# The local-attention layers: where a pass ends and the next one begins

## The chip, the cores and the metric

One core of a Trainium2 chip runs the whole program. Its engines are TensorE (PE, with PEld for its weight loads), VectorE (DVE), ScalarE (ACT), GpSimd (POOL) and SyncE (SP), which issues the DMAs. The metric is the device time of one execution in microseconds (us), the median of several runs. One further execution was taken by the hardware profiler.

## The reference

x has 4 batches of 1024 tokens with 256 features. Four blocks follow each other, each adding to x: a cross-attention to a context, a routed feed-forward of eight experts, a second cross-attention, and the block this change touches, two layers (DEPTH = 2) of local attention with a gated feed-forward. Cut to what matters, that block is

```python
for l in range(2):
    h = shift_token(x)                       # second half of the features comes from the token before
    q, k, v = split(h @ wqkv[l])             # 8 heads of 64
    q, k = l2norm(q) * qs, l2norm(k) * ks
    q, k = rotary_xpos(q, k)
    o = local_attention(q, k, v)             # windows of 128 tokens, each sees itself and the one before
    x = x + o @ wo[l]
    h = layernorm(shift_token(x)) * lg + lb
    a, g = split(h @ w1[l] + b1[l])          # 682 each
    x = x + (a * gelu(g)) @ w2[l] + b2[l]
return x
```

The first `x` of this block is itself `x + block(layernorm(x))`: the layers work on a normalized copy, and the copy from before is added at the end.

## The kernel before, in words

The function `local_layers` (from line 1809 of the profile) runs these layers. There are 8 passes: a hardware loop `Fori` over the 4 batches on every engine, and inside it the two layers written out. One pass is one layer of one batch: 8 tiles of 128 tokens (n), each worked in two units of four heads (g = 2n, 2n+1), then the feed-forward in two quarters q = 0, 1 of 512 tokens. The order of the work on each engine is written out by hand; engines meet only at semaphores. `at(signal, n)` waits for the n-th event of a signal in this pass; while `at_pass[0] = i + 1` is set, the same calls mean the next pass.

The steps of one tile in the attention, by engine:

- `query_key(n, m)` (PE, L2174): queries (m = 0) and keys (m = 1) into the PSUM tile QK, four instructions of 512 columns each. `squares(n)` (ACT, L2414) squares them, `sum_squares(n)` (DVE, L2554, L2555) sums by head, `inverse_norms(n)` (POOL, L2097) takes the power -0.5, `rotate(n)` (DVE, L2559, L2563) multiplies by the turns and sets QK free, `rotated(n)` (DVE, L2617) adds the two halves into RQ, `scale_k(n)` (DVE, L2569) scales the keys.
- `turn_qk(n)` (PE, L2195) transposes RQ into the PSUM tiles T[0] and T[1]; ACT copies them to QT and KT (L2422, L2424). `values(n)` (PE, L2186) makes V, which ACT keeps (L2418).
- `scores(g)` (PE, L2209) into SC; `mask_max(g)` (DVE, L2634) masks and takes the row minimum; `exp(g)` (ACT, L2430); `inverse(g)` (DVE, L2641); `turn_e(g)` (PE, L2228), copies to ET (ACT, L2441); `times_v(g)` (PE, L2243, L2247) into OB; `head_out(g)` (DVE, L2648).
- `project(n)` (PE, L2256) and `x1_out(n)` (DVE, L2653) add to x. Three DMAs bring the shifted rows to H; `h_parts`, `h_whole`, `normalize(n)` (DVE, L2666 to L2675) make the layer norm; `turn_x(n)` (PE, L2267) and `keep_x(n)` (ACT, L2454) make HN, which the feed-forward reads.

The feed-forward of a quarter has six chunks: `gate_value(q, ch)` (PE, L2290, the last narrow chunk L2285) into QK and SC in turn, Gelu on ACT (L2492), `gated(q, ch)` on DVE (L2688, L2681). Then four `down(q, s)` (PE, L2300, 12 instructions each) into T[0] and T[1], and `x2_out(q, p)` (DVE, L2694) adds two tiles to x.

What stands around the places of the change: 

- The first gate chunk of a pass follows the whole attention: `turn_e(U - 1)`, `gate_value(0, 0)`, `project(N - 2)`, `times_v(U - 1)`, `gate_value(0, 1)`, `project(N - 1)`. In the seventh tile (n = 6) PE has no `query_key` left to do.
- In the first quarter, at chunk 3, DVE adds b2 to x (L2753, two instructions); in the second layer it also adds the kept copy XR there (L2751) and takes the statistics of the next batch (`x_stats`, L2525, L2530), all before `gated(0, 4)`.
- At the end of a pass PE does `query_key(0, ...)` of the next pass, then the four `down` of the last quarter, with `turn_x2(2)` between them in the first layer (transposes of the new x for the next layer, L2143; ACT keeps them in XTA, L2389, L2390), and `turn_x2(3)` behind them. DVE does `first_tile()` (squares, turns and sum of tile 0 of the next pass) ahead of the last two `x2_out`.
- The next pass then begins on PE with `values(0)`, `turn_qk(0)`, `query_key(1, 0)`, `scores(0)`, `query_key(1, 1)`, `scores(1)`; on DVE with `scale_k(0)` (in the first layer only; else it was done before), `mask_max(0)`, `sum_squares(1)`, `rotate(1)`; on ACT with a one-element Exp that loads its table (L2462), `keep_v(0)`, `keep_qk(0)`, `squares(1)`, `exp(0)`.
- SP waits for the last `down` (w2_done) and then loads w1, w2 and small tables of the next layer (L2004 to L2012), and in the second layer it stores the last two pairs of result tiles behind that (L2062).

A boundary between passes is called inner where the second layer follows the first within a turn of the batch loop (four of them), and outer where the batch loop turns (three). Ahead of the loop a prologue loads, normalizes and turns the first batch (PE L2152 to L2160, DVE from L2572).

Of the kernel before, what the change touches and what calls it, by code (L numbers as in the profile page):

```python
# [1808 lines left out]
def local_layers(nc, c, w, scratch, out):  # L1809
# [32 lines left out]
    with ExitStack() as es:  # L1842
# [147 lines left out]
        with nc.Block() as block:  # L1990
# [79 lines left out]
            def _(gp):  # L2070
# [13 lines left out]
                for j in range(4):  # L2084
# [4 lines left out]
                    gp.tensor_tensor(rs[:, 1, pair], rs[:, 0, pair], mhalf[:, 0:2], ALU.pow).then_inc(first_rstd, 1)  # L2089
                gp.sem_inc(pool_sum, 1)  # L2090
                gp.sem_inc(rs_ready.sem, 1)

                def layer(i, then):
                    def inverse_norms(n):

                        gp.wait_ge(ss_ready.sem, ss_ready.now(i, n))
                        gp.tensor_tensor(rn[:, n % 2, :, :].rearrange("p h a -> p (h a)"), ssm[:], mhalf[:], ALU.pow).then_inc(rn_ready.sem, 1)  # L2097

# [15 lines left out]
                    inverse_norms(0)  # L2114
                    inverse_norms(1)
                    for n in range(N):
# [4 lines left out]
                        if n + 2 < N:  # L2121
                            inverse_norms(n + 2)
                    inverse_deviation(N - 2)
                    inverse_deviation(N - 1)
                    if then is not None:
                        inverse_deviations(then)

# [5 lines left out]
            def _(pe):  # L2133
# [17 lines left out]

                turn_xs(0, 0)  # L2152
                pe.wait_ge(first_w, 16)
                pe.wait_ge(xa_kept.sem, xa_kept.now(0, 0))
                for m in range(2):
                    for k in range(DC):
                        ins = pe.matmul(QK[:, m * 512:(m + 1) * 512], XTA[:, k, 0:P], wqkv[:, k, m * INNER:(m + 1) * INNER], start=(k == 0), stop=(k == DC - 1))
                ins.then_inc(qk_done.sem, 1)
                for j in range(1, 4):
                    turn_xs(0, j)  # L2160
                with pe.Fori(0, BATCH) as b:
                    for l in range(DEPTH):
                        i = b * DEPTH + l
                        at_pass = [i]

                        def at(q, n):
                            pe.wait_ge(q.sem, q.now(at_pass[0], n))

                        def query_key(n, m):

                            if n and m == 0:
                                at(qk_read, n - 1)
                            for k in range(DC):
                                ins = pe.matmul(QK[:, m * 512:(m + 1) * 512], XTA[:, k, n * P:(n + 1) * P], wqkv[:, k, m * INNER:(m + 1) * INNER],  # L2174
                                                start=(k == 0), stop=(k == DC - 1))
                            if m:
                                ins.then_inc(qk_done.sem, 1)

                        def values(n):

                            if n > 3:
                                at(hn_ready, n - 4)
                            elif n:
                                at(v_kept, n - 1)
                            for k in range(DC):
                                ins = pe.matmul(VB[:], XTA[:, k, n * P:(n + 1) * P], wqkv[:, k, 2 * INNER:3 * INNER], start=(k == 0), stop=(k == DC - 1))  # L2186
                            ins.then_inc(v_done.sem, 1)

                        def turn_qk(n):
                            for m, (ready, kept, turned) in enumerate(((q_ready, ep_kept, q_turned), (k_ready, eo_kept, k_turned))):  # L2190
                                at(ready, n)
                                if n:
                                    at(kept, 2 * n - 2)
# [689 lines left out]
```

## Time and profile before

| | |
|---|---|
| median of 3 runs | 3178.43 us (3173.35 to 3179.14) |
| the profiled execution | 3179.36 us, span 3177.4 us, granted TensorE clock 0.963 |
| PE busy | 2939.0 us (92%) |
| DVE, ACT, POOL busy | 1746.3, 1470.3, 702.3 us |
| this block, from the end of the other blocks | from 1564 us to the end of the span |

In a timeline row the columns are start, duration, engine, line, operation, output <- input, count, and in brackets the idle time of that engine just before, with what ended it. Rows of several instructions give the time from the first start to the last end. "issue" means that the engine waited for nothing that the profile shows.

### The profile page before, as it was taken

What the parts mean: (1) busy time and instruction counts of PE and PEld (TensorE: products, weight loads), DVE (VectorE), ACT (ScalarE), POOL (GpSimd) and SP (SyncE); (2) the same over time, 40 slices, a digit from 0 to 9 for tenths busy, and PEclk for the clock granted to TensorE, in tenths of its full rate; (3) what the DMA queues carried; (4) which work ended last, traced back from release to release, by engine and by line L of the source; (5) the groups of instructions that cost most, each with busy time, mean ns of one, the idle gap of its engine ahead of it and who ended that gap; (6) DMA issues with size and microseconds to landing.
All of it is one profiled execution on the core that took longest, in us unless ns stands there. A gap on an engine that the chain in (4) does not pass through costs nothing.

```text
span 3177.4 us, 53882 instructions
## 1 busy us (share of the span) xinstructions
PE 2939.0 (92%) x18120; PEld 1940.0 (61%) x18121; DVE 1746.3 (55%) x4990; ACT 1470.3 (46%) x4048; POOL 702.3 (22%) x894
## 2 busy tenths in 40 slices
PE   8979999996999979999789999899989999899997
PEld 4557777774565657777556565565655656566564
DVE  5546666663222237777665464645646456474563
ACT  5546666661111116666455362544625446264451
POOL 5511221111000014333032131322313223131220
PEclk9989999998999989999899999999999999999998
DMA  4482322221000011110211001111011110201102
GB/s 131 124 263 63 99 90 68 84 78 37 22 21 23 20 50 33 41 40 26 94 22 52 30 11 39 55 50 31 10 58 37 50 32 9 67 27 50 32 11 73
DMA packets 154229, 171.17 MB, mean 54 GB/s; under 512 B 34081, under 2 KB 142933, under 8 KB 149749
## 3 DMA queue, kind: packets, MB, share of 16 engines
q1 hardware_dynamic: 149173, 149.38, 15.7%
q0 software_dynamic: 4800, 18.49, 1.7%
q8 instruction: 146, 2.39, 0.3%
q14 instruction: 110, 0.90, 0.1%
HBM read 104.72 MB, written 54.71 MB: 50 GB/s over the span
## 4 chain that ended last, share of the span: by engine, by line
PE 29%; DVE 12%; issue 6%; ACT 4%; DMA 0%; DVEq 0%; POOL 0%; SPq 0%; ACTq 0%; POOLq 0%
PE s_T L2300 5%; PE s_QK L2290 4%; PE s_SC L2290 3%; PE s_QK L2174 3%; DVE s_SBE L2634 3%; ACT s_SBE L2430 2%; PE s_T L2256 2%; PE s_OB L2243 2%; PE s_SC L2209 2%; PE s_VB L2186 2%; PE s_T L2228 2%; DVE s_ss L2554 2%; DVE s_M L2563 1%; DVE s_RQ L2617 1%; DVE s_M L2559 1%
## 5 line engine op out<-in xcount | busy, mean ns | idle before, releaser
L2634 DVE CUSTOM_DVE_ANT_0 s_SBE<-s_SC,s_mask,s_rn 128x256 f32<-128x256 f32 (+1 forms) x512 | 208.1, 461 | 197.9 <-issue 185.8
L2430 ACT ACTIVATE s_SBE<-s_SBE,s_nm 128x256 f32<-128x256 f32 (+1 forms) x512 | 248.2, 490 | 85.1 <-DVE s_nm L2634 85.1
L2097 POOL TENSOR_TENSOR s_rn<-s_ssm,s_mhalf 128x16 f32<-128x16 f32 x64 | 185.8, 2903 | 433.6 <-DVE s_ssm L2555 433.6
L2174 PE MATMUL s_QK<-s_wqkv,s_XTA 128*128 128x512 f32 x512 | 258.4, 632 | 11.8 <-DVE s_M L2563 11.8
L1688 ACT ACTIVATE s_E<-s_SC,s_mn 128x154 f32<-128x154 f32 x512 | 194.3, 392 | 137.8 <-DVE s_mn L1735 137.8
L1246 PE MATMUL s_A<-gate_up,s_XT 128*128 x560 | 254.8, 598 | 2.8 <-ACT s_XT L1299 2.8
L943 ACT ACTIVATE s_E<-s_E,s_pm 128x1178 f32<-128x1178 f32 x128 | 162.4, 1270 | 45.8 <-DVE s_pm L1069 45.8
L838 PE MATMUL s_T<-ident,s_E 128*128 128x128 f32 (+1 forms) x1280 | 178.4, 278 | 1.4 <-ACT s_E L943 1.1
L1305 ACT ACTIVATE s_SG<-s_A 128x512 f32<-128x512 f32 x70 | 41.8, 597 | 296.2 <-PE s_A L1246 296.1
L838 PEld LDWEIGHTS s_T<-ident,s_E 128*128 128x128 f32 (+1 forms) x1280 | 135.9, 137 | 61.5 <-ACT s_E L943 49.8
L1246 PEld LDWEIGHTS s_A<-gate_up,s_XT 128*128 128x128 f32 x560 | 106.1, 192 | 109.0 <-issue 106.2
L2290 PE MATMUL s_QK<-s_HN,s_w 128*128 128x512 f32 x384 | 172.7, 592 | 0.0
L1316 DVE COPY s_HT<-s_T 128x512 f32<-128x512 f32 x70 | 48.4, 692 | 222.8 <-PE s_T L1261 222.8
L2209 PE MATMUL s_SC<-s_KT,s_QT 64*128 64x256 f32 (+1 forms) x1024 | 139.9, 392 | 28.3 <-ACT s_KT L2424 28.3
L933 ACT COPY s_ET<-s_T 128x512 f32<-128x512 f32 x256 | 137.5, 589 | 46.9 <-PE s_T L838 46.8
L2447 ACT COPY s_RB<-s_OB 128x256 f32<-128x256 f32 x128 | 47.6, 372 | 238.8 <-PE s_OB L2247 238.8
L2104 POOL TENSOR_TENSOR s_RD<-s_rden,s_ones 128x256 f32<-128x256 f32 x128 | 121.1, 946 | 164.8 <-DVE s_rden L2641 164.8
L2300 PE MATMUL s_T<-s_w,s_SBE 128*128 128x256 f32 x640 | 154.7, 391 | 0.0
L2209 PEld LDWEIGHTS s_SC<-s_KT,s_QT 64*128 64x128 f32 x1024 | 86.5, 188 | 107.6 <-issue 97.4
L2228 PE MATMUL s_T<-ident,s_SBE 128*128 128x128 f32 x960 | 132.4, 282 | 20.4 <-ACT s_SBE L2430 20.4
L1749 DVE COPY s_EM<-s_T 128x384 f32<-128x384 f32 (+1 forms) x256 | 142.8, 570 | 11.3 <-PE s_T L1609 11.3
L2174 PEld LDWEIGHTS s_QK<-s_wqkv,s_XTA 128*128 128x128 f32 x512 | 93.1, 200 | 89.8 <-issue 74.2
(318 smaller groups left out, 6444.5 us busy)
## 6 DMA issues: line engine op xcount, KB each, us to landing
scratch_regions<-s_zero SPq DMA_DIRECT2D x32, 516.0 KB, 5.6
s_w<-in_w SPq DMA_DIRECT2D x9, 1368.0 KB
s_wqkv<-in_wqkv SPq DMA_DIRECT2D x8, 1536.0 KB, 7.0
s_X<-in_x SPq DMA_DIRECT2D x64, 128.0 KB, 2.6
gate_up<-in_gate_up SPq DMA_DIRECT2D x8, 1024.0 KB, 19.1
scratch_x<-s_X SPq DMA_DIRECT2D x64, 128.0 KB, 2.1
s_wo<-in_wo SPq DMA_DIRECT2D x9, 512.0 KB, 7.3
s_X<-scratch_regions SPq DMA_DIRECT2D x35, 129.0 KB, 2.0
```

Source lines behind the costliest of these rows:

```text
L838: ins = pe.transpose(T[n % 2][0:rows, at * P:(at + 1) * P], E[:, j % 2, r, k * P:k * P + rows], ident[:])
L943: a.activation(E[:, j % 2, r, :], E[:, j % 2, r, :], ACT.Exp, scale=-1.0, bias=pm[:, j % 2, r, 2:3], accum_out=den[:, j % 2, r:r + 1]).the ...
L1246: ins = pe.matmul(A[u % 2][:, n, :], XT[:, s % 2, k, :], GU[:, bass.ds(groups[s], 1), (e * DC + k) * 2 + n, :].rearrange("p a n -> p (a n) ...
L1688: a.activation(E[:, g % 2, k, i * NCTX:(i + 1) * NCTX], SC[g % 2][:, k, i * NCTX:(i + 1) * NCTX], ACT.Exp, scale=-1.0, bias=mn[:, g % 2, 2 ...
L2097: gp.tensor_tensor(rn[:, n % 2, :, :].rearrange("p h a -> p (h a)"), ssm[:], mhalf[:], ALU.pow).then_inc(rn_ready.sem, 1)
L2174: ins = pe.matmul(QK[:, m * 512:(m + 1) * 512], XTA[:, k, n * P:(n + 1) * P], wqkv[:, k, m * INNER:(m + 1) * INNER], start=(k == 0), stop= ...
L2209: ins = pe.matmul(SC[:, first:r * 512 + (h // 2 + 1) * 2 * P], QT[rows, pair, :], KT[rows, pair, max(n, 1):n + 2, :].rearrange("p a n -> p ...
L2228: ins = pe.transpose(T[m][:, h * P:(h + 1) * P], E[:, g % 2, h, m * P:(m + 1) * P], ident[:])
L2290: ins = pe.matmul(a[:, m * 512:m * 512 + GW], w1[:, k, 1 - m, ch * P:(ch + 1) * P], HN[:, k, q * GW:(q + 1) * GW], start=(k == 0), stop=(k ...
L2300: ins = pe.matmul(T[s // 2][:, s % 2 * D:(s % 2 + 1) * D], (U_last if ch == WIDE else U_wide[:, ch, :])[:, s * P:(s + 1) * P], w2[:, ch, : ...
L2430: ins = a.activation(E[:, g % 2, h, keys], SM[:, g % 2, h, keys], ACT.Exp, scale=-1.0, bias=nm[:, g, h:h + 1], accum_out=den[:, g, h:h + 1])
L2634: ins = v.tensor_tensor_reduce(SM[:, g % 2, h, skip:], SC[:, h % 2 * 512 + h // 2 * 2 * P + skip:h % 2 * 512 + (h // 2 + 1) * 2 * P], mask ...
```

## The change

The work between two passes, the place of the first gate chunk, and the place of two DVE steps are changed.

- End of a pass on PE: after the second `down` of the last quarter come `values(0)`, both `query_key(1, ...)` and `turn_q(0)` of the next pass; after the third comes `turn_k(0)`, then in the first layer `turn_x2(2)`. The third and fourth `down` write to OB instead of T[1], and the last `x2_out` reads OB.
- The next pass begins with `scores(0)`, then in the second layer `turn_x2(3)`, then `query_key(2, 0)`, `scores(1)`. `turn_qk` is split into `turn_q` and `turn_k`.
- DVE: before the last `x2_out` it now does `scale_k(0)` in both layers, `sum_squares(1)` and `rotate(1)`. ACT: the table load, `keep_v(0)`, `squares(1)`, `keep_q(0)`, `keep_k(0)` and, in the first layer, `keep_x2(2)` stand at the end of a pass. POOL: `inverse_norms` of tiles 0 and 1 likewise.
- Tile 6: `turn_x(3)` ahead of `turn_q(7)`, `keep_x(3)` ahead of `exp(13)`, and `gate_value(0, 0)` between `turn_k(7)` and `scores(14)`.
- First quarter on DVE: the addition of b2 moves from chunk 3 to chunk 4 (behind `normalize(7)`), `x_stats` from chunk 3 to chunk 5; the addition of XR stays at chunk 3.
- The prologue does `values(0)`, `query_key(1, ...)`, `turn_q(0)`, `turn_k(0)` and the DVE and ACT steps that go with them, and the last pass does them too, for a pass that does not come.

```diff
 # PE
+                        if l:
+                            turn_x2(b, 2 * NG - 1)
+                        query_key(2, 0)
                         for n in range(N):
                             scores(2 * n + 1)
...
-                            if n + 2 < N:
+                            if n and n + 2 < N:
                                 query_key(n + 2, 0)
+                            if n + 2 == N:
+                                turn_x(n - 3)
                             if n + 1 < N:
-                                turn_qk(n + 1)
-                            if n > 2:
+                                turn_q(n + 1)
+                                turn_k(n + 1)
+                            if n > 2 and n + 2 != N:
                                 turn_x(n - 3)
                             if n + 2 < N:
                                 query_key(n + 2, 1)
+                            elif n + 2 == N:
+                                at(b_loaded, 4 + W2_LOADS)
+                                gate_value(0, 0)
...
-                        at(b_loaded, 4 + W2_LOADS)
-                        gate_value(0, 0)
                         project(N - 2)
...
                             for s in range(S):
                                 down(q, s)
-                                if q == NG - 1 and s == 2 and l == 0:
-                                    turn_x2(2 * NG - 2)
-                        if l == 0:
-                            turn_x2(2 * NG - 1)
+                                if s == 1:
...
+                                    values(0)
+                                    query_key(1, 0)
+                                    query_key(1, 1)
...
+                                    at(x2_ready, 2 * NG - 2)
...
+                                    turn_q(0)
+                                if s == 2:
+                                    at(x2_ready, 2 * NG - 3)
...
+                                    turn_k(0)
+                                    if l == 0:
+                                        at(v_kept, 0)
+                                        turn_x2(b, 2 * NG - 2)
 # ACT, end of a pass
+                        a.activation(warmed[:], ident[:, 0:1], ACT.Exp)
                         at_pass[0] = i + 1
                         squares(0)
+                        keep_v(0)
+                        squares(1)
+                        keep_q(0)
+                        keep_k(0)
                         if l == 0:
-                            keep_x2(2 * NG - 2)
-                            keep_x2(2 * NG - 1)
+                            keep_x2(b, 2 * NG - 2)
 # DVE
-                        if l == 0:
-                            scale_k(0)
                         mask_max(0)
-                        sum_squares(1)
-                        rotate(1)
...
+                                if q == 0 and ch == 4:
                                     for k in range(NG):
                                         step(v.tensor_tensor(X[:, k * S:(k + 1) * S, :], ... b2 ..., ALU.add))
-                                if l + 1 == DEPTH and q == 0 and ch == 3:
+                                if l + 1 == DEPTH and q == 0 and ch == 5:
                                     v.wait_ge(xs_loaded.sem, xs_loaded.now(b + 1, 0))
                                     x_stats(b + 1)
...
                             for p in range(2):
-                                if ahead and (p == 0 or l == 0):
+                                if ahead:
                                     at_pass[0] = i + 1
-                                    first_tile() if p == 0 else scale_k(0)
+                                    if p == 0:
+                                        first_tile()
+                                    else:
+                                        scale_k(0)
+                                        sum_squares(1)
+                                        rotate(1)
                                     at_pass[0] = i
                                 x2_out(q, p)
```

## Rows read from the trace of the kernel before

**Rows 1.** The page: busy time of each engine, share of the span, instructions.
```profile
PE 2939.0 (92%) x18120; PEld 1940.0 (61%) x18121; DVE 1746.3 (55%) x4990; ACT 1470.3 (46%) x4048; POOL 702.3 (22%) x894
```

**Rows 2.** Timeline, an inner boundary, from the end of the last products to the third tile.
```profile
2178.89 0.69 DVE L2694 TENSOR_TENSOR s_X<-s_T,s_X 128x512 f32<-128x512 f32 x1 [3.53 <-PE s_T L2300]
...
2180.68 0.38 ACT L2390 COPY s_XTA<-s_VB 128x256 f32<-128x256 f32 x1
...
2181.20 1.96 PE L2186 MATMUL s_VB<-s_wqkv,s_XTA 128*128 128x512 f32 x4 [0.83 <-ACT s_XTA L2390]
...
2182.99 1.04 PE L2195 MATMUL s_T<-ident,s_RQ 128*128 128x128 f32 x8
...
2186.45 0.35 DVE L2634 CUSTOM_DVE_ANT_0 s_SBE<-s_SC,s_mask,s_rn 128x128 f32<-128x128 f32 x1 [6.86 <-issue]
...
2189.26 0.39 ACT L2430 ACTIVATE s_SBE<-s_SBE,s_nm 128x128 f32<-128x128 f32 x1
...
2193.07 0.17 DVE L2641 RECIPROCAL s_rden<-s_den 128x4 f32<-128x4 f32 x1
...
2197.82 0.57 ACT L2424 COPY s_KT<-s_T 128x512 f32<-128x512 f32 x1
...
2199.40 1.13 PE L2209 MATMUL s_SC<-s_KT,s_QT 64*128 64x256 f32 x8
```

**Rows 3.** Timeline, two outer boundaries (from 1984 us and from 2769 us).
```profile
1984.93 0.69 DVE L2694 TENSOR_TENSOR s_XR<-s_T,s_X 128x512 f32<-128x512 f32 x1 [3.69 <-PE s_T L2300]
...
1989.24 0.69 DVE L2569 TENSOR_TENSOR s_RQ<-s_RQ,s_rn 128x512 f32<-128x512 f32 x1 [3.62 <-issue]
...
2002.57 0.17 DVE L2641 RECIPROCAL s_rden<-s_den 128x4 f32<-128x4 f32 x1
...
2769.96 0.69 DVE L2694 TENSOR_TENSOR s_XR<-s_T,s_X 128x512 f32<-128x512 f32 x1 [3.69 <-PE s_T L2300]
...
2786.03 0.17 DVE L2641 RECIPROCAL s_rden<-s_den 128x4 f32<-128x4 f32 x1
```

**Rows 4.** One line, L2569: the idle time of DVE ahead of it.
```profile
  issue: 11.0, 3
```

**Rows 5.** Busy time by stretch; PEclk is the granted clock (1.00 is 2.4 GHz).
```profile
1990.00:1992.00 2.00, 2.00 (x6) 1.48 (x7) 0.00 (x0) 0.59 (x1) 0.00 (x0) 0.50 0.82 193
2286.00:2288.00 2.00, 2.00 (x19) 1.67 (x18) 1.81 (x12) 0.21 (x1) 0.17 (x1) 0.55 0.00 0
```

**Rows 6.** Timeline, tile 6 and the end of the attention.
```profile
2282.35 0.38 PE L2267 MATMUL s_VB<-ident,s_H 128*128 128x128 f32 x2
...
2284.76 1.14 PE L2209 MATMUL s_SC<-s_KT,s_QT 64*128 64x256 f32 x8 [2.02 <-ACT s_KT L2424]
...
2290.29 0.51 ACT L2430 ACTIVATE s_SBE<-s_SBE,s_nm 128x256 f32<-128x256 f32 x1
...
2300.17 3.60 PE L2290 MATMUL s_QK<-s_HN,s_w 128*128 128x512 f32 x8
...
2303.61 1.89 PE L2256 MATMUL s_T<-s_wo,s_OT 128*128 128x256 f32 x8
```

**Rows 7.** Timeline, second layer, first quarter, from chunk 3 to the products.
```profile
2320.82 2.48 DVE L2751 TENSOR_TENSOR s_X<-s_X,s_XR 128x1024 f32<-128x1024 f32 x2
...
2323.34 2.48 DVE L2753 TENSOR_TENSOR s_X<-s_X,s_b 128x1024 f32<-128x1024 f32 x2
...
2329.28 0.72 DVE L2688 SCALAR_TENSOR_TENSOR s_SBE<-s_QK,s_b,s_GE 128x512 f32<-128x512 f32 x1
...
2330.37 0.69 PE L2267 MATMUL s_VB<-ident,s_H 128*128 128x128 f32 x2 [5.87 <-DVE s_H L2675]
...
2335.01 2.32 PE L2300 MATMUL s_T<-s_w,s_SBE 128*128 128x256 f32 x10
```

**Rows 8.** Timeline, the end of the run: the loads that wait for the last products.
```profile
3162.50 0.36 SPq L2004 DMA_DIRECT2D s_w<-in_w  x1
```

**Rows 9.** Timeline, the first tile of the first pass.
```profile
1609.37 0.17 DVE L2641 RECIPROCAL s_rden<-s_den 128x4 f32<-128x4 f32 x1
```

More of the change, by code:

```diff
@@ L2150, in turn_xs, with at, query_key @@
                     turn_pair(XS, 2 * j, xa_turned)
+                at_pass = [0]
+                def at(q, n):
+                    pe.wait_ge(q.sem, q.now(at_pass[0], n))
+                def query_key(n, m):
+                    if n and m == 0:
+                        at(qk_read, n - 1)
+                    for k in range(DC):
+                        ins = pe.matmul(QK[:, m * 512:(m + 1) * 512], XTA[:, k, n * P:(n + 1) * P], wqkv[:, k, m * INNER:(m + 1) * INNER],
+                                        start=(k == 0), stop=(k == DC - 1))
+                    if m:
+                        ins.then_inc(qk_done.sem, 1)
@@ new lines, in values, with turn_rows @@
+                def values(n):
+                    if n > 3:
+                        at(hn_ready, n - 4)
+                    elif n > 1:
+                        at(v_kept, n - 1)
+                    for k in range(DC):
+                        ins = pe.matmul(VB[:], XTA[:, k, n * P:(n + 1) * P], wqkv[:, k, 2 * INNER:3 * INNER], start=(k == 0), stop=(k == DC - 1))
+                    ins.then_inc(v_done.sem, 1)
+                def turn_rows(n, m, done):
+                    for k in range(IC):
+                        ins = pe.transpose(T[m][:, k * P:(k + 1) * P], RQ[:, m, k * P:(k + 1) * P], ident[:])
+                    ins.then_inc(done.sem, 1)
@@ new lines, in project, with turn_x @@
+                def project(n):
+                    at(ot_ready, 2 * n + 1)
+                    at(ep_kept, min(2 * n + 3, U - 1))
+                    if n == N - 1:
+                        at(x1_ready, N - 2)
+                    for k in range(IC):
+                        ins = pe.matmul(T[0][:, 0:D], OT[:, n % 2, k, :], wo[:, k, :], start=(k == 0), stop=(k == IC - 1))
+                    ins.then_inc(y_done.sem, 1)
+                def turn_x(n):
+                    at(h_normed, n)
+                    if n + 3 < N:
+                        at(v_kept, n + 3)
+                    else:
+                        at(hn_ready, n - 1)
+                    for k in range(DC):
+                        ins = pe.transpose(VB[:, k * P:(k + 1) * P], H[:, n % HR, k * P:(k + 1) * P], ident[:])
+                    ins.then_inc(x1_turned.sem, 1)
@@ L2163, in _ @@
                         i = b * DEPTH + l
[L2164 to L2193, printed above, removed]
-                                for k in range(IC):
-                                    ins = pe.transpose(T[m][:, k * P:(k + 1) * P], RQ[:, m, k * P:(k + 1) * P], ident[:])
-                                ins.then_inc(turned.sem, 1)
@@ L2402, in _ @@
+                keep_xs(0, 2)
+                keep_xs(0, 3)
                 with a.Fori(0, BATCH) as b:
```

435 lines of the change are left out of this document (234 added, 201 removed).

## The prediction

> **What bounds the kernel now.** I read the page first: TensorE is busy 92% of the span [rows 1], yet parts of that are matmuls at half clock, so the share alone does not say what a hidden microsecond is worth. Then I read the timeline of one pass from its last products to the next pass's last products, because the changed block repeats: 8 passes, and 4 inner and 3 outer boundaries between them. Three kinds of place have TensorE waiting, and the change touches all three. (1) The boundary: after the last product the engines hand one tile from one to the other. From the start of the last `x2_out` to the first reciprocal, `inverse(0)`, 14.2 us pass at an inner boundary (2193.07 - 2178.89) [rows 2], 17.6 and 16.1 us at two outer ones [rows 3]. (2) Tile 6 of the attention, where TensorE has no `query_key` left: it idles 2.02 us before `scores(14)` [rows 6]. (3) The first quarter of the second layer: TensorE idles 5.87 us until VectorE has normalized tile 7 [rows 7]. After each of these idles the granted clock falls to 0.50, that is 1.2 GHz, for some us [rows 5], so a wait costs more than its length.
>
> **The change, part by part.** The sum is made against the profiled execution: 3179.36 us, of which 3177.4 are span; it is 0.9 us above the median of 3178.43.
>
> *A. First gate chunk into tile 6.* The chunk is 8 instructions; the next group starts 3.44 us after it (2303.61 - 2300.17) [rows 6]. In its new place it needs `hn_ready(3)`: `turn_x(3)`, at 2282.35 before [rows 6], loses the eight transposes of `turn_qk(7)` ahead of it (1.0 us, as in [rows 2]) and ends near 2281.7; two copies of 0.4 on ScalarE follow (by L2390, [rows 2]), so the chunk runs from about 2282.6 to 2286.1 and `scores(14)` starts 1.3 us later than its 2284.76 [rows 6]. That delay has to be caught before `exp(14)`, which started at 2290.29 [rows 6]. It is: the idle of 2.02 us is filled, so TensorE keeps its clock, and what follows `scores(14)` (`times_v(12)`, `turn_e(13)`), which ran at 0.55 of the clock in 2286 to 2288 [rows 5], runs at full clock and ends no later. `mask_max(14)` starts near 2287.2 and takes at most twice the 1.2 us of the half-width one of [rows 2], so it ends by 2289.6, still before 2290.29. At the end of the attention `project(6)` then follows `turn_e(15)` but for ScalarE's copy of the first half: at most 0.57 (by L2424, [rows 2]), I take 0.35 since the second half is still being turned meanwhile. So 3.44 - 0.35 = 3.1 us a pass, 8 x 3.1 = 24.8 us. Bounds: 1.8 a pass if the 1.3 us is not caught, 3.44 if the copy hides too.
>
> *B. b2 and `x_stats` later on VectorE (second layer only).* Before, VectorE does XR, b2 and `x_stats` in one stretch from 2320.82 to 2329.3, and only then `gated(0, 4)` and `normalize(7)`; TensorE waits, and its first product runs at half clock, so that the second one starts at 2335.01 [rows 7]. After: XR ends at 2323.30, `gated(0, 4)` 0.72, `normalize(7)` 0.4 (2330.37 - 2329.28 - 0.72), so `turn_x(7)` goes at about 2324.5 instead of 2330.37; b2 takes 2.48 to 2326.9, `gated(0, 5)` 0.75 to 2327.7. The first product does its ten instructions of chunks 0 to 4 meanwhile and waits 0.7 us for the last; the second starts near 2328.2: 6.8 us earlier, 4 x 6.8 = 27.2 us. `x_stats` (3.4 us) is late next, in front of `x2_out(0, 0)`, which is needed only by the first product of the second quarter, three products of 2.6 and six chunks of up to 3.44 us on [rows 6, 7]: nothing. In the first layer b2 ends before the products need its chunk, before and after: nothing. Bounds: 5.0 (the wait of 5.87 less a wait for `gated(0, 5)`, no clock gain) to 7.2.
>
> *C. The boundary.* Added between the last four products: `values(0)` 1.8 us (2182.99 - 2181.20), `query_key(1)` 3.4 (the eight instructions have the shape of the gate chunk), eight transposes 0.9 [rows 2, 6]. That is 6.0 us by which the last product is later. ScalarE's and VectorE's shares (`squares(1)` to `rotate(1)`, some 5 us) run beside the third and fourth product, and end before the last `x2_out` is due.
> Inner boundary, what is left after it: `x2_out` 0.69, turn and copies to 2181.06, so 2.2 us in all (2181.06 - 2178.89), beside which `mask_max(0)` (four instructions at 0.27, 1.2 us) is hidden, and then `exp(0)`, four instructions at 0.39 with their read-outs, 1.7 us [rows 2]. `inverse(0)` then comes 4.0 us after `x2_out` instead of 14.2: 14.2 - 4.0 - 6.0 = 4.2 us.
> From there to `scores(2)` took 6.33 us, while KT, on which it depends, was there after 5.32 [rows 2]: `query_key(2, 0)` stood in between and no longer does. Of the 0.9 I take 0.6, since TensorE now has short gaps there and may fall to the lower clock for part of `query_key(2, 1)`. Inner: 4 x 4.8 = 19.2 us.
> Outer boundary: VectorE stands idle 3.62 us behind `x2_out` with nothing that it waits for, three times 11.0 us in all, which is the turn of the batch loop [rows 3, 4]. Before, `scale_k(0)` came after it; now `mask_max(0)` does, so the turn stays on the path: 0.69 + 3.62 + 1.2 + 1.7 = 7.2 us to `inverse(0)`. Gains 17.6 - 7.2 - 6.0 = 4.4 twice and 16.1 - 13.2 = 2.9 once, with 0.6 each: 13.5 us. C is 32.7. Bounds: inner 1.5 to 5.2, outer 1 to 8.6 (turn hidden).
>
> The Trainium skill speaks on this turn. Advanced Engine Details and Errata, section Sequencer Loop, says that the sequencer pushes engine instructions into a queue, where they wait for their semaphores, and reads on; the jump would then be made while `x2_out` still waits for the last product (3.69 us, [rows 3]) and cost nothing, which makes 3 x 3.6 us more of gain. The row disagrees: the 3.62 us stand behind `x2_out`. The Trainium skill's Runtime: NRT & Kernel Launch, section Instruction fetch mechanics, has the other reading, that a taken branch waits for a fetch of its target. I go by the row.
>
> *D. The end.* Nothing follows the last pass, but its products carry the 6.0 us of work for a pass that does not come; SP's loads start at the last product (3162.50) [rows 8] and the stores stand behind them, so the whole tail is 6.0 us later. Loss 6.0 us, fixed. At the other boundaries these loads are also 6 us later; they are first wanted in the fourth tile, over 40 us on.
>
> *E. The prologue.* The moved steps go into gaps while VectorE waits for the first statistics. `inverse(0)` of the first pass is at 1609.37 [rows 9]; going through VectorE's new order with the same durations I get 1607.2 to 1607.8, and 0.6 to 0.9 at `scores(2)`. Gain 2.5, bounds -2 to 4.
>
> Sum: 24.8 + 27.2 + 32.7 - 6.0 + 2.5 = 81.2; 3179.4 - 81.2 = 3098.
>
> **Rivals.**
> R1, the gate chunk is not caught: the 1.3 us of `scores(14)` reaches `exp(14)`. 8 x 1.3 = 10 less: 3108. For it: VectorE's `mask_max(14)` may then end only 0.7 us before `exp(14)`. Against: the recovered clock.
> R2, the loop turn is hidden behind the longer tail: 3 x 3.6 more: 3087. It is what the Trainium skill's Sequencer Loop section would give. For it: VectorE does wait 3.69 us ahead of `x2_out`, long enough for a jump [rows 3]. Against: the same wait stood there before, and the 3.62 us still came behind it.
> R3, the boundary gives little: sparse work after the last product leaves TensorE at 1.2 GHz through the first tile, as after the outer boundary now [rows 5], and each boundary keeps only about 1.5 us: 7 x 1.5 instead of 32.7, so 3120.
> R4, `x_stats` does not leave the path: it now stands before `x2_out(0, 0)` and the second quarter's norms, and the wait goes there. B falls to nothing: 3125. For it: VectorE took 8.5 us for the three steps at one stretch (2320.82 to 2329.28) [rows 7]. Against: over 20 us of room, of which it needs 4. It is also how the change would not do what it says.
> R5, slower: the sparse TensorE work after each last product leaves its clock at 1.2 GHz through the whole second tile. A tile lasts 14.2 us (2284.76 - 2199.40 over six tiles, [rows 2, 6]), and TensorE is busy nearly all of it, as in the whole span [rows 1], so at half clock it takes up to 14.2 us more: 7 x 14.2 = 99 lost against 81 won, 3197. It decides from 0.8 of a tile at each boundary on. For it: the fall after each idle [rows 5]. Against: after the 5.87 us idle the clock is back 4.6 us after TensorE takes up work, since the ten instructions from 2335.01 need 2.32 us, full speed [rows 7].
>
> **How the numbers follow.** Forecast 3098, chance 0.57 (own range 3088 to 3105); R1 0.11, R2 0.09, R3 0.13, R4 0.06, R5 0.03, no visible change 0.01. What a measurement of this kernel can tell from no change is about 0.2%, 6 us. All but R5 and the last are faster by far more. The range 3076 to 3126 has R1 to R4 inside, and at its lower end A and C at their upper bounds together (8 x 0.3 + 4 x 0.4 + 3 x 3.8 = 15.4, and 1.6 each for B and E). Faster 0.96, same 0.01, slower 0.03.
>
> **What would show it.** A: `scores(14)` at full clock behind the gate chunk, `exp(14)` at the same distance from `turn_e(12)` as before. B: `turn_x(7)` without a wait in the second layer, and the products at full clock. C: 4 us (inner) and 7.2 us (outer) from the last `x2_out` to `inverse(0)`, a 3.6 us idle of VectorE ahead of the outer `mask_max(0)`. D: the last loads 6 us after the products' old place. Wrong would be: a wait at `gate_value(0, 0)` for HN, a wait of a product for `x2_ready`, or a granted clock of 0.50 in the second tile.

## The result, and the profile after

The changed kernel takes 3100.49 us (median of 4 runs, 3099.44 to 3102.63) against 3176.76 for the kernel before (median of 4, 3173.35 to 3179.14): ratio 0.9762, 95% interval 0.9745 to 0.9778. The forecast was 3098, range 3076 to 3126. The profiled execution took 3100.69 us, 3098.9 of them span, so 78.5 us of span went (3177.4 - 3098.9), where the sum had 81.2; between the medians it is 76.3 us.

TensorE's line of the page is shorter by 24.5 us of busy time with 20 instructions more, so part of the gain is work that no longer runs at half clock [rows 1].

```profile
PE 2914.5 (94%) x18140; PEld 1919.1 (62%) x18141; DVE 1750.9 (56%) x4996; ACT 1470.1 (47%) x4052; POOL 704.2 (23%) x896
```

The timeline of an inner boundary answers to [rows 2] (start, us, engine, line, operation, tiles, idle before it and its releaser). `x2_out` is now L2770, `mask_max` L2710, `exp` L2473, `inverse` L2717, `scores` L2212.

```profile
2157.20 0.71 PE L2212 MATMUL s_SC<-s_KT,s_QT 64*128 64x128 f32 x8
2157.31 0.69 DVE L2770 TENSOR_TENSOR s_X<-s_OB,s_X 128x512 f32<-128x512 f32 x1 [1.69 <-PE s_OB L2309]
2157.97 0.35 DVE L2710 CUSTOM_DVE_ANT_0 s_SBE<-s_SC,s_mask,s_rn 128x128 f32<-128x128 f32 x1
...
2159.35 0.41 ACT L2473 ACTIVATE s_SBE<-s_SBE,s_nm 128x128 f32<-128x128 f32 x1
...
2161.03 0.18 DVE L2717 RECIPROCAL s_rden<-s_den 128x4 f32<-128x4 f32 x1 [1.89 <-ACT s_SBE L2473]
...
2166.55 1.13 PE L2212 MATMUL s_SC<-s_KT,s_QT 64*128 64x256 f32 x8 [0.77 <-ACT s_KT L2467]
```

`inverse(0)` comes 3.72 us after `x2_out` (2161.03 - 2157.31) instead of 14.2, and `mask_max(0)` has its scores before `x2_out` is through. At an outer boundary [rows 3] the same steps stand behind VectorE's jump:

```profile
1970.79 0.69 DVE L2770 TENSOR_TENSOR s_XR<-s_OB,s_X 128x512 f32<-128x512 f32 x1 [1.25 <-PE s_OB L2309]
1971.01 0.71 PE L2212 MATMUL s_SC<-s_KT,s_QT 64*128 64x128 f32 x8 [0.26 <-issue]
...
1975.42 0.06 DVE L2707 MEMSET s_fence<- 128x1 f32 x1 [3.94 <-issue]
...
1978.35 0.18 DVE L2717 RECIPROCAL s_rden<-s_den 128x4 f32<-128x4 f32 x1 [1.72 <-ACT s_SBE L2473]
...
1984.08 1.13 PE L2212 MATMUL s_SC<-s_KT,s_QT 64*128 64x256 f32 x8
```

It is 7.56 us from `x2_out` to `inverse(0)`, 3.94 of them VectorE idle with its scores long there. The idle ahead of that line (L2707, the `memset` that opens `mask_max`) adds up to 11.8 us, where L2569 had 11.0 [rows 4]:

```profile
  issue: 11.8, 3
```

The jump itself has records too, of VectorE's sequencer, the part that reads the instructions (line of the loop, DVEq for the sequencer, operation, count, ns, first and last start). The branch starts at 1970.88, just after `x2_out` has started and while it still runs; the sequencer's next instruction starts at 1975.16, 4.28 us later.

```profile
L2672 DVEq COMPARE_BRANCH  x1: 73/73/73, 1970.9 to 1970.9; - x1
L2672 DVEq FUSED_REGOPS  x1: 80/80/80, 1975.2 to 1975.2; - x1
```

Busy time by stretch (PE, PEld, DVE, ACT, POOL, then granted clock, DMA share, GB/s): behind the jump (first two lines) TensorE runs at 0.50, that is 1.2 GHz, as in [rows 5]. Behind the `inverse(0)` of an inner boundary it had 0.68 before (third line, from the kernel before, [rows 2]) and has 1.00 now, that is 2.4 GHz (fourth); behind `scores(14)` in tile 6 it had 0.55 [rows 5] and has 1.00 now (fifth).

```profile
1977.00:1979.00 2.00, 1.46 (x11) 1.19 (x10) 0.65 (x2) 1.32 (x8) 0.39 (x1) 0.50 0.61 189
1980.00:1982.00 2.00, 2.00 (x9) 1.70 (x9) 1.86 (x10) 0.28 (x2) 0.21 (x1) 0.50 0.70 217
...
2193.00:2196.00 3.00, 2.79 (x5) 1.08 (x6) 2.97 (x10) 0.00 (x0) 1.88 (x2) 0.68 0.00 0
...
2161.00:2163.00 2.00, 1.38 (x12) 0.84 (x8) 1.93 (x3) 0.59 (x2) 1.52 (x1) 1.00 0.85 288
2254.50:2256.50 2.00, 2.00 (x26) 1.83 (x25) 2.00 (x13) 0.58 (x2) 0.14 (x1) 1.00 0.03 8
```

Tile 6 and the end of the attention [rows 6], the gate chunk being L2293, `project` L2259:

```profile
2248.05 0.38 PE L2270 MATMUL s_VB<-ident,s_H 128*128 128x128 f32 x2
...
2249.69 3.67 PE L2293 MATMUL s_QK<-s_HN,s_w 128*128 128x512 f32 x8
...
2253.29 1.13 PE L2212 MATMUL s_SC<-s_KT,s_QT 64*128 64x256 f32 x8
...
2257.25 0.52 ACT L2473 ACTIVATE s_SBE<-s_SBE,s_nm 128x256 f32<-128x256 f32 x1
...
2267.69 1.97 PE L2259 MATMUL s_T<-s_wo,s_OT 128*128 128x256 f32 x8 [0.44 <-ACT s_ET L2484]
```

The idle ahead of `scores(14)` is gone, and at the end of the attention 0.44 us of wait stands where the chunk was. The second layer's first quarter [rows 7], with XR L2822, `gated` L2764 and L2757, `normalize` L2751, b2 L2825, `turn_x` L2270, products L2309:

```profile
2284.97 2.49 DVE L2822 TENSOR_TENSOR s_X<-s_X,s_XR 128x1024 f32<-128x1024 f32 x2
...
2287.67 0.75 DVE L2764 SCALAR_TENSOR_TENSOR s_SBE<-s_QK,s_b,s_GE 128x512 f32<-128x512 f32 x1 [0.21 <-DVE s_X L2822]
2288.34 0.40 DVE L2751 TENSOR_SCALAR s_H<-s_H,s_hmv,s_hrs 128x256 f32<-128x256 f32 x1
2288.66 2.48 DVE L2825 TENSOR_TENSOR s_X<-s_X,s_b 128x1024 f32<-128x1024 f32 x2
2288.80 0.44 PE L2270 MATMUL s_VB<-ident,s_H 128*128 128x128 f32 x2
...
2292.06 0.70 PE L2309 MATMUL s_T<-s_w,s_U_last 128*128 128x256 f32 x2 [0.66 <-DVE s_U_last L2757]
```

`turn_x(7)` waits no more, and the first product waits 0.66 us for `gated(0, 5)`. The end [rows 8]: the weights' loads are issued before the last stores.

```profile
3083.68 0.36 SPq L2004 DMA_DIRECT2D s_w<-in_w  x1
3083.69 0.69 DVE L2770 TENSOR_TENSOR s_XR<-s_OB,s_X 128x512 f32<-128x512 f32 x1 [1.25 <-PE s_OB L2309]
...
3092.30 1.05 SPq L2062 DMA_DIRECT2D y<-s_XR  x2
```

### The profile page after: what moved, and what is told of

Read it like the earlier page. It is cut to its first block and busy times, and to the rows that moved or that the text cites. A ratio compares the mean times of both kernels' runs of the same rounds, so it can differ in the third digit from the quotient of the medians.

```text
span 3098.9 us, 53976 instructions
## 1 busy us (share of the span) xinstructions
PE 2914.5 (94%) x18140; PEld 1919.1 (62%) x18141; DVE 1750.9 (56%) x4996; ACT 1470.1 (47%) x4052; POOL 704.2 (23%) x896
## 5 line engine op out<-in xcount | busy, mean ns | idle before, releaser
L2710 DVE CUSTOM_DVE_ANT_0 s_SBE<-s_SC,s_mask,s_rn 128x256 f32<-128x256 f32 (+1 forms) x512 | 208.0, 460 | 153.0 <-issue 153.0
L2473 ACT ACTIVATE s_SBE<-s_SBE,s_nm 128x256 f32<-128x256 f32 (+1 forms) x512 | 248.3, 490 | 86.7 <-DVE s_nm L2710 86.5
L2293 PE MATMUL s_QK<-s_HN,s_w 128*128 128x512 f32 x384 | 173.3, 594 | 0.3
L2212 PE MATMUL s_SC<-s_KT,s_QT 64*128 64x256 f32 (+1 forms) x1024 | 139.7, 392 | 25.8 <-ACT s_KT L2467 15.9
L2212 PEld LDWEIGHTS s_SC<-s_KT,s_QT 64*128 64x128 f32 x1024 | 86.7, 188 | 106.2 <-issue 89.9
L1735 DVE TENSOR_REDUCE s_mn<-s_SC 128x4 f32<-128x616 f32 x128 | 102.3, 799 | 63.6 <-PE s_SC L1600 61.9
L2246 PE MATMUL s_OB<-s_ET,s_V 128*64 128x128 f32 x1920 | 133.1, 279 | 4.4 <-ACT s_ET L2484 4.4
## 6 DMA issues: line engine op xcount, KB each, us to landing
gate_up<-in_gate_up SPq DMA_DIRECT2D x8, 1024.0 KB, 19.2
```

The lines of the kernel that those rows point to most:

```text
L2212: ins = pe.matmul(SC[:, first:r * 512 + (h // 2 + 1) * 2 * P], QT[rows, pair, :], KT[rows, pair, max(n, 1):n + 2, :].rearrange("p a n -> p ...
L2246: pe.matmul(OB[r * HDL:(r + 1) * HDL, k * P:(k + 1) * P], V[:, n + m, head * HDL:(head + 1) * HDL], ET[:, g % 2, m, 2 * k + r, :], start=( ...
L2293: ins = pe.matmul(a[:, m * 512:m * 512 + GW], w1[:, k, 1 - m, ch * P:(ch + 1) * P], HN[:, k, q * GW:(q + 1) * GW], start=(k == 0), stop=(k ...
L2473: ins = a.activation(E[:, g % 2, h, keys], SM[:, g % 2, h, keys], ACT.Exp, scale=-1.0, bias=nm[:, g, h:h + 1], accum_out=den[:, g, h:h + 1])
L2710: ins = v.tensor_tensor_reduce(SM[:, g % 2, h, skip:], SC[:, h % 2 * 512 + h // 2 * 2 * P + skip:h % 2 * 512 + (h // 2 + 1) * 2 * P], mask ...
```

## The experiments

Ten kernels, each timed against the kernel before (two_v has one execution alone), which had medians of 3171 to 3172 us in these comparisons. Kernels of different comparisons are therefore set against each other by their ratios and by the spans of their profiled executions (changed kernel: 0.9762, 3098.9).

**A undone (no_gate).** 

> The changed kernel with part A alone undone: the first gate chunk stands behind the attention again. Theory (A is an addition that the other parts do not touch): the trace of the changed kernel gives 3.2 us a pass from scores(2) to turn_x(7), of which 0.4 is given back before the first products, so 2.8 x 8 = 22 us come back: 3123. Upper reading (the whole chunk of 3.44 us was hidden): 3100.5 + 27.5 = 3128. Rival R1 of the prediction (the delay of scores(14) reaches exp(14)): only 1.8 a pass, 3115. Rival (the idle that the chunk filled is now filled by the overlapped boundary's work anyway): under 8 us, below 3109.

```diff
-                            elif n + 2 == N:
-                                at(b_loaded, 4 + W2_LOADS)
-                                gate_value(0, 0)
...
+                        at(b_loaded, 4 + W2_LOADS)
+                        gate_value(0, 0)
                         project(N - 2)
```

3119.87 us, ratio 0.983 (0.981 to 0.985), span 3122.3: 23.4 us more span, or 0.0068 x 3172 = 22 by the ratios. `turn_x(3)` and `keep_x(3)` go back with the chunk. A is worth what the trace of the changed kernel gives. Its size varies, though: from `scores(2)` to `turn_x(7)` the eight passes lose 1.5 to 4.3 us, and the four runs spread over 8.5 us (3115.55 to 3124.08) where those of the changed kernel spread over 3.2. The timeline of the profiled execution shows a variation of this kind from pass to pass: behind the same idle, `scores(14)` takes 2.08 us in one pass and 1.13 in another, with a granted clock of 0.50 (2078.5 to 2080.5) and 1.00 (2642.5 to 2644.5). That the runs differ for the same reason is not shown, since one execution was traced.

```profile
2077.46 2.08 PE L2212 MATMUL s_SC<-s_KT,s_QT 64*128 64x256 f32 x8 [2.02 <-ACT s_KT L2464]
...
2641.40 1.13 PE L2212 MATMUL s_SC<-s_KT,s_QT 64*128 64x256 f32 x8 [2.01 <-ACT s_KT L2464]
```

**B undone (no_b2).** 

> The changed kernel with part B alone undone: b2 and x_stats back behind the XR addition at chunk 3. Theory (VectorE's stretch of 8.5 us holds up gated(0, 4), normalize(7) and the first product in the second layer): 6.8 x 4 = 27 us back in the second layers, while the first layers win the 0.4 us that their first product now waits for gated(0, 5), 4 x 0.4 = 1.6: 3100.5 + 25.6 = 3126. Rival (b2 and x_stats have only gone to another wait, ahead of the second quarter, so that moving them back costs little): under 10 us, below 3110. Lower reading (the wait but no clock gain): 4 x 5.0 - 1.6 = 18, 3119.

```diff
-                                if q == 0 and ch == 4:
+                                if q == 0 and ch == 3:
                                     for k in range(NG):
...
-                                if l + 1 == DEPTH and q == 0 and ch == 5:
+                                if l + 1 == DEPTH and q == 0 and ch == 3:
```

3125.37 us, ratio 0.9851 (0.9832 to 0.9869), span 3124.5, 25.6 more, which is the theory's number (28 by the ratios). The wait comes back in all four second layers, which lose 6.3 to 7.8 us each from `scores(2)` to the second `x2_out`; one of them:

```profile
2300.51 0.69 PE L2270 MATMUL s_VB<-ident,s_H 128*128 128x128 f32 x2 [5.86 <-DVE s_H L2751]
```

In the first layer the products start 0.41 us sooner (10.84 instead of 11.25 us from `turn_x(7)` to the second `x2_out`), but `turn_x(7)` comes 0.26 later, so three of the four passes win 0.15, not the 0.4 expected, and one wins nothing. No run moves b2 or `x_stats` alone in the second layer, so B is shown as one step.

**The old boundary with A and B (old_boundary).** 

> The kernel before with parts A and B alone: the old boundary, end and prologue. Theory (the parts add): 22.4 + 25.6 = 48 us faster than before, 3129, so that C, D and E together are worth 28 us. Rival (the parts lean on one another, and the boundary's overlap is worth what it is only with A and B, or the other way round): more than 8 us from 3129 to either side.

Its diff against the kernel before is A's and B's alone, as in the change. 3125.19 us, ratio 0.9849 (0.9831 to 0.9868), span 3125.7: A and B bring 51.7 us of span together (theory 48), C, D and E 26.8 (28). By the ratios it is 48 and 28. The parts add within 4 us. The largest piece of span that does not stands at the old outer boundaries and is the clock there: from the last `x2_out` to `scores(2)` the three take 66.7 us here and 71.3 before (2.3 us of it go again in the first pass). TensorE, idle for 3.01 us here and for 2.94 before, falls to half clock in one and not in the other (first the kernel before, then this one, the 5 us with `query_key(1, 0)` in both):

```profile
1990.00:1995.00 5.00, 5.00 (x12) 2.46 (x14) 0.00 (x0) 0.59 (x1) 0.00 (x0) 0.50 0.66 178
```

```profile
1979.00:1984.00 5.00, 4.49 (x20) 2.27 (x20) 1.62 (x10) 0.58 (x1) 0.00 (x0) 1.00 0.67 180
```

**VectorE's loop written out (unrolled_v).** 

> The changed kernel with the batch loop of VectorE alone written out, four bodies one behind the other and no jump; the other engines keep their loops. Theory 1 (the jump is what costs the 3.6 us behind the last x2_out at the three outer boundaries): from x2_out to inverse(0) 3.7 to 4.2 us instead of 7.5, 3 x 3.5 = 10 us less, 3090. Theory 2 (the wait is for code that has to be fetched, jump or not, since each body is far longer than what an engine holds): still 7.5 us, 3100. Theory 3 (VectorE's jump is hidden already and ScalarE's, of 1.6 us before, ends last): 5 to 6 us, 3 x 2 = 6 less, 3094.

```diff
-                with v.Fori(0, BATCH) as b:
+                for b in range(BATCH):
```

3083.55 us, ratio 0.972 (0.9702 to 0.9739), span 3081.1. From `x2_out` to `inverse(0)` 4.05, 3.77 and 4.11 us instead of 7.56, 7.65 and 7.47:

```profile
1968.76 0.69 DVE L2770 TENSOR_TENSOR s_XR<-s_OB,s_X 128x512 f32<-128x512 f32 x1 [1.25 <-PE s_OB L2309]
...
1969.95 0.06 DVE L2707 MEMSET s_fence<- 128x1 f32 x1
...
1972.81 0.18 DVE L2717 RECIPROCAL s_rden<-s_den 128x4 f32<-128x4 f32 x1 [1.71 <-ACT s_SBE L2473]
```

Theory 1: the jump costs, and the code behind it is no slower for being new code. It brought more than the 10 us expected, because `scores(2)` now comes 5.52 us after `inverse(0)` at the outer boundaries too (5.73 to 6.92 with the jump): the three boundaries gain 13.4 us (3.72 + 4.95 + 4.76), 10.7 of them ahead of `inverse(0)` and 2.7 behind it, where the granted clock is 1.00 now (1973 to 1978) instead of 0.50. The other 4 lie outside them: every pass is 0.2 to 0.4 us shorter elsewhere, the stage began 1.3 us earlier, and the end is 0.7 us shorter.

**Two bodies a turn (two_v).** 

> The changed kernel with VectorE's batch loop of two turns of two bodies each: one outer boundary keeps the jump, two have none, and all waits still compare with register values, as in the changed kernel. With all four bodies written out the three boundaries had 3.8 to 4.1 us from x2_out to inverse(0). Theory 1 (the jump costs): 7.5 us at the second outer boundary, 3.7 to 4.1 at the first and third. Theory 2 (what costs is not the jump but that waits are compared with registers which have to be worked out anew for each batch, and the written-out kernel had constants): 7.5 us or near it at all three. Time by theory 1: 3100.5 - 2 x 4.5 = 3092; by theory 2: 3100.

```diff
-                with v.Fori(0, BATCH) as b:
-                    for l in range(DEPTH):
+                with v.Fori(0, BATCH // 2) as two:
+                    for half in range(2):
+                        b = two * 2 + half
+                        for l in range(DEPTH):
```

3089.57 us, span 3087.7. 4.01, 7.59 and 4.25 us: the boundary that keeps the jump keeps the wait. These are `mask_max(0)` at the first and at the second:

```profile
1969.22 0.06 DVE L2709 MEMSET s_fence<- 128x1 f32 x1 [0.39 <-PE s_SC L2212]
...
2339.67 0.06 DVE L2709 MEMSET s_fence<- 128x1 f32 x1 [3.96 <-issue]
```

Theory 2, the register values, is out: the first and third boundary, which have registers and no jump, lose the wait.

**All five loops written out (unrolled).** 

> The changed kernel with the batch loops of all five engines written out. Theory (with VectorE's jump gone the other engines' jumps lie beside the last product and the last x2_out): the same as with VectorE's alone written out, 3083.5 within 3 us, 3.7 to 4.1 us from x2_out to inverse(0). Rival 1 (TensorE's or ScalarE's jump still adds to the first tile, where scores(2) comes 5.5 us after inverse(0)): 2 to 6 us less, 3078 to 3081. Rival 2 (four times the code on each engine is fetched late): slower than 3088, with idle stretches named issue on TensorE.

The same edit on each engine. 3080.84 us, ratio 0.9709 (0.9688 to 0.973), span 3079.5. The time does not decide: it lies within 3 of the theory's 3083.5 and also in rival 1's 3078 to 3081. The trace says more. From the first `scores(2)` to the last `x2_out` it is 4.1 us shorter than unrolled_v (the first `scores(2)` is 1.9 later and the tail 0.6 longer). Of these, 1.7 us stand at the three outer boundaries (3.55 us to `inverse(0)`, 5.38 from there to `scores(2)`), where rival 1 has the other jumps, and 2.3 at inner boundaries and within the passes, where no engine jumps; their cause stays open. Rival 2 has nothing.

**The loads later (late_loads).** 

> The changed kernel with SP's loads of the first layer's second-half weights moved: not after the last product of a batch's second layer, but at the top of the next turn of SP's batch loop, behind the landing of that batch's stores, and the one for a batch that does not come is left out. Theory 1 (VectorE's 3.6 us behind the last x2_out of a batch do not depend on what the DMA queues carry; the loads only hold up the last stores): 7.5 us from x2_out to inverse(0) as in the changed kernel; at the end the last store is issued some 1 us after x2_out instead of 8.6, so the tail behind the last x2_out falls from 15.2 to about 7.4 us: 3100.5 - 7.8 = 3093. Theory 2 (VectorE's code is fetched through queues that the 2 MB of weights fill just then): the idle ahead of mask_max(0) falls from 3.6 to about 1.6 us, 3 x 2 more: 3087. Rival (the loads come too late for the first chunk and for keep_x(0) in the fourth tile): a wait for b_loaded there, slower than 3100.

```diff
                     sp.wait_ge(stored.sem, stored.prev(b, N // 2 - 1))
+                    load_b(0)
                     load_x(XR, b, xr_loaded)
...
-                            if j == N // 4:
+                            if j == N // 4 and l + 1 < DEPTH:
                                 sp.wait_ge(w2_done.sem, w2_done.now(i, N - 1))
-                                load_b((l + 1) % DEPTH)
+                                load_b(l + 1)
```

The load ahead of the loop goes too, and the last wait counts one load less. 3085.95 us, ratio 0.973 (0.971 to 0.9751), span 3083.2. Behind the last `x2_out` (3079.80) 3.4 us remain of 15.2, where I expected 7.4: I had taken the stores' landing from the kernel in which they shared the queues with the loads. VectorE's jump lies between the two theories: 3.04, 2.87 and 2.58 us instead of 3.94, 4.02 and 3.85, and to `scores(2)` the three boundaries gain 3.8 us. The rival did not come: no wait of TensorE or ScalarE in the passes ends on a DMA. In the jump's idle the DMA share is 0.94 in the changed kernel (first line) and 0.30 here (second). Some instruction packets move around it (third and fourth: queue and kind, packets, MB, share, of the changed kernel from 1971 to 1975.5; the q8 packet falls before the idle). They do not show a fetch by the jump, since such packets move at this place in unrolled_v too, where VectorE has no jump (one on each queue from 1969 to 1973):

```profile
1971.50:1975.40 3.90, 2.14 (x9) 0.71 (x5) 0.00 (x0) 0.00 (x0) 0.00 (x0) 1.00 0.94 318
```

```profile
1971.30:1974.30 3.00, 2.46 (x12) 1.03 (x11) 0.00 (x0) 0.00 (x0) 0.00 (x0) 1.00 0.30 96
```

```profile
q8 instruction: 1, 0.02, 1.7%
q14 instruction: 2, 0.02, 1.0%
```

So about 1.1 us of the jump (means of the three: 3.94 and 2.83) goes with the loads, and 2.6 to 3.0 us do not.

**`mask_max(0)` ahead of the jump (mask_ahead).** 

> The changed kernel with the next pass's scores(0) on TensorE and mask_max(0) on VectorE moved ahead of the loop's jump, behind the last x2_out; the jumps stay. Theory (the jump only delays what stands behind it on VectorE): x2_out 0.69, mask_max(0) 1.2, then the jump of 3.6 beside exp(0), so inverse(0) comes 5.5 us after x2_out instead of 7.5: 3 x 2.0 = 6 us, 3094. Rival 1 (the jump grows or goes to another place, since the same fetch is waited for wherever it stands, and scores(0) holds up TensorE's own jump): within 2 us of 3100. Rival 2 (exp(0) comes so much earlier that the first tile runs at full clock, 5.5 us from inverse(0) to scores(2) instead of 5.7 to 6.9): 3 us more, 3091.

```diff
                                 x2_out(q, p)
+                        at_pass[0] = i + 1
+                        mask_max(0)
+                        at_pass[0] = i
```

TensorE's `scores(0)` moves likewise, and both stand once ahead of the loop. 3095.42 us, ratio 0.9759 (0.974 to 0.9779), by which hardly anything is gained; the span is 3092.2, 6.7 shorter, of which 2.9 are a stage that began sooner. The theory failed: `inverse(0)` comes 6.61, 6.53 and 7.60 us after `x2_out`, not 5.5, and with `scores(2)` the three boundaries gain 2.7 us. VectorE's idle has grown to 4.78, 4.70 and 5.77 us, although `exp(0)` was through by 1971.02:

```profile
1967.51 0.69 DVE L2776 TENSOR_TENSOR s_XR<-s_OB,s_X 128x512 f32<-128x512 f32 x1 [1.25 <-PE s_OB L2309]
...
1974.12 0.18 DVE L2723 RECIPROCAL s_rden<-s_den 128x4 f32<-128x4 f32 x1 [4.78 <-issue]
...
L2696 DVEq COMPARE_BRANCH  x1: 73/73/73, 1968.3 to 1968.3; - x1
L2696 DVEq FUSED_REGOPS  x1: 80/80/80, 1974.0 to 1974.0; - x1
```

Rival 1 holds: over half of what the order should bring is given back by a longer jump. The sequencer's records (last two lines) show where it starts. The branch comes at 1968.27, 0.76 us after the start of `x2_out` and while three of the four instructions of `mask_max(0)` have yet to start, the last of which begins at 1968.99. So the sequencer does run ahead of instructions that wait only for their engine. From the branch to the sequencer's next instruction it takes 5.72, 5.65 and 6.72 us, where the changed kernel has 4.28, 4.37 and 4.20. Why it is longer stays open; the DMA share in it is 0.87 to 0.91, no more than in the changed kernel.

**The last pass without the moved steps (no_tail).** 

> The changed kernel with all batch loops written out, in which the last pass alone leaves out what the change had moved in between the last four products (values(0), query_key(1), turn_q(0), turn_k(0) and their parts on the other engines), since no pass follows. Theory (part D: these steps delay the end by their own length of 6.0 us, and the last loads and stores with it): 3080.8 - 6.0 = 3075, the stretch from the third to the last x2_out 4.8 us instead of 10.8 in that pass. Rival (the end is set by SP's loads, which wait for something else, so that the tail grows by what the products lose): 3080.

```diff
-                                if q < NG - 1:
+                                if q < NG - 1 or (b, l) == (BATCH - 1, DEPTH - 1):
                                     continue
```

3073.3 us, ratio 0.9689 (0.9661 to 0.9717). In the last pass the stretch from the third to the last `x2_out` is 4.38 us instead of 10.40, so the moved steps cost 6.0 there; behind it 15.0 us remain, as in unrolled (15.1). The other 3.8 us of the difference in span (3079.5 - 3069.7) are the first pass, whose stage began 3.5 us sooner, which no edit touches: starts differ by up to 5 us between executions.

**All together (best).** 

> The changed kernel with all batch loops written out, no work at all for a pass that does not come (in the last pass also no query_key(0), no x_stats, no norms and turns of the next batch's tiles), the loads of late_loads, and b2 at chunk 3 again in the first layer (chunk 4 in the second). Theory (the terms add): 3080.8, less 6.0 for the moved steps, 3.4 for query_key(0), 3 to 4 for turn_xs, 11.8 at the end behind the last x2_out as in late_loads, 4 x 0.4 for b2: 3055. Rival (one tail hides another, so that only the larger counts): 3062 or more.

3056.57 us (3053.44 to 3059.93), ratio 0.9638 (0.961 to 0.9666), span 3051.3: better than both kernels. The terms add within 2 us: 24.3 less than unrolled by the medians, where 25.8 to 26.8 were expected. b2 back at chunk 3 in the first layer returns 0.25 us a pass, not 0.4 (181.59 instead of 181.83).

## Why the prediction was right, by its own steps

The stretches between marked instructions of both traces, pass by pass, give each term its measured size.

| step | predicted | measured |
|---|---|---|
| A and B, first layers | 12.4 | 11.1 |
| A and B, second layers | 39.6 | 38.2 |
| C, four inner boundaries | 19.2 | 22.4 |
| C, three outer boundaries | 13.5 | 11.3 |
| D | -6.0 | -6.3 |
| E (and the stage's start) | 2.5 | 1.8 |
| sum | 81.2 | 78.5 |

**A** held. What follows `scores(14)` runs at full clock (1.00 instead of 0.55); `scores(14)` itself, which the prediction named as the sign, takes 1.13 us as it took 1.14 before [rows 6] and tells nothing. And `exp(14)` starts 10.1 us after `turn_e(12)` (2257.25 - 2247.17), before 10.3: the delay is caught, R1 did not come. From `scores(2)` to `turn_x(7)` a first layer wins 3.19 us, where 3.1 were reckoned; the wait for ScalarE's copy, taken as 0.35, is 0.44.

**B** held in its mechanism, and R4 did not come: `x2_out(0, 0)` finds `x_stats` done (it ends at 2295.30, the second product at 2295.34). Its size was 6.4 us a pass (38.2 / 4 - 3.19), not 6.8; taken out of the changed kernel (no_b2) it is 6.9 in the mean. "In the first layer nothing" was wrong by 0.41 us: there too the first product waits for `gated(0, 5)`, which stands behind b2 at chunk 4.

**C, inner** was better than its term, and the failing step is the 0.6 from `inverse(0)` to `scores(2)`: it is 5.52 us now against 6.33 in two passes and 7.05 and 7.08 in the others, a gain of 0.8 to 1.6. The prediction read this step in one pass of 6.33 and feared a lower clock for the new order; it was the old order that had it (0.68 in 2193 to 2196, 0.50 in 1799.9 to 1803), and the new one keeps 1.00. The last `x2_out` moved by 6.02 us, as worked out from the rows, and `inverse(0)` follows it by 3.72 instead of 4.0.

**C, outer** was worse, by two things. The jump is 3.85 to 4.02 us, not 3.62 (old_boundary, with the old order there, has 3.83 to 3.91, so the new order does not explain it, and the cause stays open), so that `inverse(0)` comes 7.5 us after `x2_out` and not 7.2. And the 0.6 behind it came as 0.61, -0.25 and 0.29, since TensorE runs at 1.2 GHz for some us behind that wait. R3 is therefore true at these boundaries for some of the first tile and not beyond: each still keeps 2.9 to 4.7 us, and the second tile is at full clock (1.00 in 1988 to 1990), so that R5 fell with it.

**R2 and the jump.** The jump did not hide, but the prediction's price for hiding it, 3 x 3.6, was short: 13.4 us in the run without it, because 2.7 us of clock come with it. The row was the better guide: VectorE waited 1.25 us for the last product ahead of `x2_out`, the branch started 0.09 us after `x2_out` had, and the 3.94 us came behind it. The prediction named for R2 the Trainium skill's Advanced Engine Details and Errata, section Sequencer Loop, by which the sequencer pushes engine instructions into a queue and reads on. The traces agree with it for instructions that wait for their engine (mask_ahead) and not for the wait on the last product. The Trainium skill's Runtime: NRT & Kernel Launch, section Instruction fetch mechanics, has a taken branch fetch its target by DMA when the target lies outside the part that is held. The runs agree in that the wait stands with the jump and goes with it (two_v), and that it is shorter when the DMA engines carry less (late_loads); that a fetch is what it waits for, no run here shows, and the longer wait of mask_ahead under the same DMA share stays unexplained.

**D** was sized right: 6.0 us in the last products and 0.3 in the tail. What the prediction left alone is larger: loads for a pass that does not come stand in front of the last stores, before the change [rows 8] as after it, and cost 11.8 us of the 15.2 at the end (late_loads, best).

**E** is 2.4 us from the first statistics to `scores(2)`, as forecast; no run takes it out alone. The stage itself began 0.55 us later in this execution.

That the sum came within 2.7 us owes something to luck: C's two errors have opposite signs (+3.2 and -2.2), and the rest is -1.3, -1.4, -0.3 and -0.7.

## What to carry to other kernels

Measure what is left between a pass's last product and the next pass's first exchange of engines, and move whatever does not need that product in between the last products; count its own work against the gain in every pass, the last one included. A loop's jump on an engine of the critical chain is a term of its own: write that engine's loop out (13.4 us at three boundaries here) rather than put work ahead of the jump (2.7). And an idle of TensorE can be worth filling even where the filler delays the next step (tile 6: 1.4 us later, 3.19 us won), because the clock behind the idle is part of its price and differed from pass to pass here (no_gate).

## What was not expected of the hardware

- VectorE's jump has no fixed length. As idle of the engine it is 3.62 to 3.72 us before, 3.85 to 4.02 after, 2.58 to 3.04 with the DMA engines some 30% busy, and 4.70 to 5.77 when `mask_max(0)` stands ahead of it under the same loads.
- The jump starts while the engine still works: 0.09 us after the start of `x2_out`, or before three instructions of `mask_max(0)` have begun. What it did not pass is the wait for the last product, of 1.25 us after and 3.69 before.
- TensorE idles of the same length, 2.02 us (no_gate) and some 3 us (before and old_boundary), were followed by half clock in one pass or execution and by full clock in another; the four runs of no_gate, with the idles of 2.02 us, spread over 8.5 us, those of the changed kernel, with these idles filled, over 3.2.
- Four bodies of code one behind the other cost nothing that shows: in unrolled it is 5.38 us from `inverse(0)` to `scores(2)` in all eight passes, where the changed kernel has 5.52 at best.
